# Causal attention and a sign-weight MLP on eight cores: products for the row maxima placed among the score products, with a new step order

### What is the reference?

```python
def block(x):                                   # x: 4 x 1024 x 128
    q, k, v = split(layernorm(x) @ c_attn_w.T + c_attn_b)       # 16 heads of width 8
    q, k = rope(q @ q2l_w.T + q2l_b), rope(k @ kv2l_w.T + kv2l_b)   # to width 32
    v = v @ kv2l_w.T + kv2l_b
    att = softmax(mask((q @ wqk_w.T + wqk_b) @ k.T * 32 ** -0.5))  # causal
    x = x + (att @ v @ l2o_w.T + l2o_b) @ cproj_w.T + cproj_b
    h = layernorm(x)
    h = relu(s0 * [h, -h] @ signs(k0)) * 2      # 256 -> 512
    h = relu(s1 * h @ signs(k1)) * 2            # 512 -> 512
    return x + s2 * h @ signs(k2)               # 512 -> 128
```

### What does the change do?

The matmuls of a B step now come from a generator. Of the two steps behind an S, those B steps whose head is on other rows than the two heads of S (heads 2 and 3 beside 0 and 1, and the reverse) are riders: their matmuls are issued between those of S, placed by a count of columns already issued. 45 of the 84 B steps become riders. The heads of B come in the order 2, 3, 0, 1, the list of steps is new, three new steps H are one dummy matmul of 512 columns each, and two spreads of a bias over a tile move from VectorE to ScalarE.

```diff
@@ -92,9 +92,11 @@
     return [(h, piece) for piece in pieces for h in HEADS]
 
 
-HEADS = (2, 0, 3, 1)
+HEADS = (2, 3, 0, 1)
 JOBS = [[max_jobs(g, half) for half in range(2)] for g in range(NG)]
 W_COLS = [[slice(0, HALF), slice(HALF, NQ)]] + [[slice(0, NQ)]] * (NG - 1)
+RIDERS = 2
+START_COLS = 5
 MLP_STEPS = ("turn_y", "project", "turn_xn", "layer0", "layer1", "layer1_end", "layer2")
 
 
@@ -102,21 +104,23 @@
 
 
 ORDER = """
-    C T:0 T:1 N L:0:q0:0 L:0:k0:0 J:q:1 J:q:0 L:0:k1:0 L:0:k1:1 L:0:q0:1 J:k:0 J:k:1 L:0:q1:0 L:0:k0:1 Q:0:0 L:0:q1:1 W:0:0 K:0:1 K:0:0
-    L:1:k0:1 L:1:k1:1 B:0:1:1 L:2:q:0 L:2:k0:0 B:0:1:2 B:0:1:3 W:1:0 B:0:1:4 L:2:q:1 M:0:0 L:2:k1:0 B:0:1:5 L:2:k0:1 B:0:1:6 B:0:1:7
...
-    S:0:0:0 R:0 B:1:1:3 S:0:0:1 B:1:1:4 W:2:0 Q:1:0 F:0 Q:2:0 M:0:1 S:0:1:0 S:0:1:1 B:1:1:5 B:1:1:6 B:1:1:7 V:0:0 V:0:1 Y:0 S:1:0:0
...
+    C T:0 T:1 N L:0:k1:0 L:0:q0:0 L:0:q0:1 J:k:1 J:q:0 J:k:0 L:0:q1:0 J:q:1 L:0:q1:1 L:0:k1:1 L:0:k0:0 L:0:k0:1 Q:0:0 W:0:1
+    K:0:0 W:0:0 Q:0:1 U:0 B:0:0:0 K:0:1 B:0:0:1 B:0:0:2 L:1:q:0 B:0:0:3 B:0:1:0 B:0:0:4 B:0:0:5 L:1:k1:0 L:1:q:1 H:0
+    L:1:k0:0 L:2:k0:0 B:0:0:6 B:0:1:1 B:0:0:7 U:1 B:0:1:2 B:0:1:3 H:1 L:1:k0:1 M:0:0 B:0:1:4 B:0:1:5 B:0:1:6 L:1:k1:1
+    L:2:q:0 W:1:0 B:0:1:7 B:0:1:8 L:2:k1:0 K:1:0 Q:1:0 F:0 K:1:1 B:0:1:9 B:0:1:10 L:2:q:1 L:2:k0:1 G B:0:1:11 L:2:k1:1
+    L:3:q:0 B:1:1:0 B:1:1:1 L:3:q:1 F:1 B:1:1:2 L:3:k0:0 B:1:1:3 L:3:k1:0 B:1:1:4 H:2 B:0:1:12 L:3:k1:1 B:0:1:13 L:3:k0:1
+    B:0:1:14 S:0:0:0 B:1:1:5 B:0:1:15 B:1:1:6 F:2 S:0:0:1 B:1:1:7 R:0 S:0:1:0 B:1:1:8 B:1:1:9 W:2:0 Q:2:0 S:0:1:1 B:1:1:10
...
+    B:2:1:13 S:2:1:1 B:2:1:14 V:2:0 B:3:1:0 B:3:1:1 S:2:2:0 S:2:2:1 B:2:1:15 B:3:1:2 V:2:1 R:2 S:2:3:0 S:2:3:1 B:3:1:3
+    B:3:1:4 M:2:1 V:2:2 S:3:0:0 B:3:1:5 S:3:0:1 B:3:1:6 B:3:1:7 V:2:3 B:3:1:8 S:3:1:0 B:3:1:9 Y:2 B:3:1:10 B:3:1:11 S:3:1:1
+    S:3:2:0 B:3:1:12 B:3:1:13 V:3:0 S:3:2:1 B:3:1:14 B:3:1:15 S:3:3:0 R:3 V:3:1 S:3:3:1 M:3:1 E:1 V:3:2 S:4:0:0 B:2:0:0
+    B:1:0:1 Y:3 V:3:3 S:4:0:1 B:1:0:2 B:1:0:3 S:4:1:0 E:2 E:3 M:1:0 P S:4:1:1 S:4:2:0 B:3:0:0 B:2:0:1 V:4:0 S:4:2:1 B:2:0:2
+    B:2:0:3 S:4:3:0 V:4:1 S:4:3:1 S:5:0:0 B:3:0:1 S:5:0:1 B:3:0:2 B:3:0:3 V:4:2 M:2:0 S:5:1:0 S:5:1:1 Y:4 V:4:3 M:3:0
+    S:6:0:0 S:6:0:1 E:4 V:5:0 V:5:1 Y:5 X:1:turn_y S:6:1:0 S:6:1:1 E:5 X:1:project S:7:0:0 S:7:0:1 V:6:0 V:6:1 Y:6 S:7:1:0
+    S:7:1:1 X:1:turn_xn E:6 V:7:0 V:7:1 E:7 Y:7 X:1:layer0 X:0:turn_y X:0:project X:1:layer1 X:1:layer1_end X:0:turn_xn
+    X:1:layer2 X:0:layer0 X:0:layer1 X:0:layer1_end X:0:layer2
 """
...
 """
 ON_DVE = {(0, "q0", 0), (0, "q0", 1), (0, "k0", 0), (0, "k0", 1), (1, "q", 1), (1, "k0", 1), (1, "k1", 1)}
 SUM_ON_DVE = {(0, "q0"), (0, "k0")}
@@ -156,6 +160,22 @@
     _bank = min(_free, key=lambda b: JOB_NO[LAST_JOB[b]] if b in LAST_JOB else -1)
     JOB_BANK[_step], JOB_BEFORE[_step] = _bank, LAST_JOB.get(_bank)
     LAST_JOB[_bank] = _step
+
+
+
+def beside(step):
+
+    at = STEPS.index(step) + 1
+    riders = []
+    for other in STEPS[at:at + RIDERS]:
+        if other[0] != "B" or JOBS[other[1]][other[2]][other[3]][0] // 2 == step[3]:
+            break
+        riders.append(other)
+    return riders
+
+
+BESIDE = {step: beside(step) for step in EXP_NO}
+RIDING = {rider for riders in BESIDE.values() for rider in riders}
 
 HALVES_DONE = (1, 0)
 
@@ -459,16 +479,56 @@
 
                 return tile[h * L:(h + 1) * L, columns]
 
+            def maxima(step):
+
+                g, half, k = step[1:]
+                h, pieces = JOBS[g][half][k]
+                if JOB_BEFORE[step]:
+                    pe.wait_ge(*job_left(JOB_BEFORE[step]))
+                job = bank[JOB_BANK[step]]
+                if k == 0:
+                    pe.wait_ge(mask_in, DMA)
+                    for chunk in range(half + 1):
+                        pe.wait_ge(k_hi_kept[g][chunk], 1)
+                    pe.wait_ge(of_half(q_hi_kept[g], half), 1)
+                place = 0
+                for i, k0, w in pieces:
+                    masked, end = k0 + w == (i + 1) * SPAN, (i, k0, w) == pieces[-1]
+                    last = nc.tensor.matmul(job[:, place:place + w], rows(q_hi[g], h, slice(i * P, (i + 1) * P)),
+                                            rows(k_hi[g], h, slice(k0, k0 + w)), start=True, stop=True, skip_group_check=True)
+                    if end and not masked:
+                        last.then_inc(job_filled, 1)
+                    yield w
+                    if masked:
+                        last = nc.tensor.matmul(job[:, place + w - SPAN:place + w], rows(u_b, h, slice(0, P)), rows(w_b, h, slice(0, SPAN)),
+                                                start=False, stop=True, skip_group_check=True)
+                        if end:
+                            last.then_inc(job_filled, 1)
+                        yield SPAN
+                    place += w
+
+            def products_of(step):
+
+                _, pieces = JOBS[step[1]][step[2]][step[3]]
+                return sum(2 if k0 + w == (i + 1) * SPAN else 1 for i, k0, w in pieces)
+
             pe.wait_ge(warm_set, 1)
             warm_up(WARM_UP[0])
 
             for step in STEPS:
                 what = step[0]
+                if what == "B":
+                    if step not in RIDING:
+                        for _ in maxima(step):
+                            pass
+                    continue
                 if step in JOB_NO:
                     if JOB_BEFORE[step]:
                         pe.wait_ge(*job_left(JOB_BEFORE[step]))
                     job = bank[JOB_BANK[step]]
-                if what == "C":
+                if what == "H":
+                    warm_up(1)
+                elif what == "C":
                     pe.wait_ge(first_in, DMA)
                     for operand, w in enumerate((wq_first, wk_first)):
                         last = nc.tensor.matmul(job[:, operand * 2 * P:(operand + 1) * 2 * P], w[:, :],
@@ -527,23 +587,6 @@
                         last = nc.tensor.matmul(job[:, t * P:(t + 1) * P], xt[n][:, t * P:(t + 1) * P], w_qkv[:, 2 * C:3 * C],
                                                 start=True, stop=True)
                     last.then_inc(job_filled, 1)
-                elif what == "B":
-                    g, half, k = step[1:]
-                    h, pieces = JOBS[g][half][k]
-                    if k == 0:
-                        pe.wait_ge(mask_in, DMA)
-                        for chunk in range(half + 1):
-                            pe.wait_ge(k_hi_kept[g][chunk], 1)
-                        pe.wait_ge(of_half(q_hi_kept[g], half), 1)
-                    place = 0
-                    for i, k0, w in pieces:
-                        last = nc.tensor.matmul(job[:, place:place + w], rows(q_hi[g], h, slice(i * P, (i + 1) * P)),
-                                                rows(k_hi[g], h, slice(k0, k0 + w)), start=True, stop=True, skip_group_check=True)
-                        if k0 + w == (i + 1) * SPAN:
-                            last = nc.tensor.matmul(job[:, place + w - SPAN:place + w], rows(u_b, h, slice(0, P)), rows(w_b, h, slice(0, SPAN)),
-                                                    start=False, stop=True, skip_group_check=True)
-                        place += w
-                    last.then_inc(job_filled, 1)
                 elif what == "M":
                     g, half = step[1:]
                     for n in range(half, 2 if g else half + 1):
@@ -566,12 +609,30 @@
                         wait_banks(S_BANKS[hp])
                     wait(pe, exp_done, m - len(S_BANKS) + 1)
                     heads = (2 * hp, 2 * hp + 1)
+                    riders = [[JOBS[r[1]][r[2]][r[3]][0], maxima(r), products_of(r)] for r in BESIDE[step]]
+                    row_free = [0] * HG
+                    run = 0
+
+                    def ride(now):
+
+                        for rider in list(riders):
+                            h, products, left = rider
+                            first = rider is riders[0]
+                            if now + START_COLS < row_free[h] or not first and (left == 1 or riders[0][0] == h):
+                                continue
+                            row_free[h] = max(row_free[h], now) + next(products) + START_COLS
+                            rider[2] -= 1
+                            if rider[2] == 0:
+                                riders.remove(rider)
+
                     for j, q0, w, diagonal, place in DUOS[half][n]:
                         keys, queries = slice(j * P, (j + 1) * P), slice(q0, q0 + w)
                         for keys_of, queries_of in ((k_hi, q_hi), (k_hi, q_lo), (k_lo, q_hi)):
                             for h, b in zip(heads, S_BANKS[hp]):
                                 nc.tensor.matmul(bank[b][:, place:place + w], rows(keys_of[g], h, keys), rows(queries_of[g], h, queries),
                                                  start=keys_of is k_hi and queries_of is q_hi, stop=False, skip_group_check=True)
```

(32 more changed lines are left out.)

### What did one profiled run look like?

One profiled execution on the slowest core, in us unless ns is written; L12 is line 12 of the kernel. 1 busy time (PEld: TensorE's weight loads), 2 busy tenths in 40 slices (PEclk: granted clock), 3 DMA queues, 4 the chain that ended last, 5 costly groups with the idle time before them and its releaser, 6 DMA issues.

```text
span 132.1 us, 4034 instructions; the slowest of 8 cores (128.7 to 132.1 us)
## 1 busy us (share of the span) xinstructions
PE 123.3 (93%) x1702; PEld 81.5 (62%) x1702; DVE 82.9 (63%) x182; ACT 72.7 (55%) x121; POOL 60.0 (45%) x64
## 2 busy tenths in 40 slices
PE   6999997999999999999999798999999999789891
PEld 2446654362224678766578476867768787579780
DVE  0562678957799737986488769957743423465521
ACT  0413765146772535993789738635868769422320
POOL 8440499979999998370398930005000002011000
PEclk9999998656885569999999999999999999999999
DMA  4896006988100000000000000000000000000101
GB/s 114 164 303 202 2 0 90 233 243 293 42 0 2 5 0 2 5 0 5 0 5 0 5 0 5 0 5 0 5 0 5 5 5 0 2 5 0 40 0 40
DMA packets 3793, 6.05 MB, mean 46 GB/s; under 512 B 416, under 2 KB 2336, under 8 KB 3776
## 3 DMA queue, kind: packets, MB, share of 16 engines
q1 hardware_dynamic: 3008, 4.72, 12.9%
q10 hardware_dynamic: 768, 1.08, 3.0%
HBM read 4.37 MB, written 0.26 MB: 35 GB/s over the span
## 4 chain that ended last, share of the span: by engine, by line
PE 81%; DVE 10%; ACT 5%; issue 2%; ACTq 0%; DVEq 0%
PE psum L573 13%; PE psum L595 12%; PE psum L540 10%; PE psum L673 5%; PE psum L450 5%; PE psum L506 5%; PE psum L579 4%; PE psum L513 4%; DVE row_max L895 3%; DVE part_max L895 3%; ACT probs L769 3%; PE psum L696 3%; PE psum L502 3%; PE psum L543 3%; PE psum L527 2%
## 5 line engine op out<-in xcount | busy, mean ns | idle before, releaser
L769 ACT ACTIVATE probs<-psum 128x896 f32<-128x896 f32 (+2 forms) x48 | 36.8, 810 | 15.7 <-PE psum L579 12.6
L895 DVE TENSOR_REDUCE row_max<-psum 128x1 bf16<-128x512 f32 (+2 forms) x52 | 30.5, 645 | 6.3 <-PE psum L543 6.3
L540 PE MATMUL psum<-k_hi,q_hi 32*128 32x512 f16 (+1 forms) x96 | 28.1, 374 | 1.6 <-DVE row_max L895 0.6
L895 DVE TENSOR_REDUCE part_max<-psum 128x1 bf16<-128x512 f32 x32 | 20.8, 688 | 7.1 <-PE psum L540 7.0
L573 PE MATMUL psum<-q_hi,k_hi 32*128 32x256 f16 (+1 forms) x192 | 24.3, 250 | 0.6 <-ACT probs L769 0.5
L573 PE MATMUL psum<-q_lo,k_hi 32*128 32x256 f16 (+1 forms) x192 | 24.1, 247 | 0.0
L573 PE MATMUL psum<-q_hi,k_lo 32*128 32x256 f16 (+1 forms) x192 | 23.9, 247 | 0.0
L579 PE MATMUL psum<-shift,pack_masks 32*128 32x64 bf16 (+3 forms) x288 | 23.7, 219 | 0.0
L595 PE MATMUL psum<-probs,vg 128*32 128x256 f32 (+3 forms) x384 | 18.1, 329 | 0.0
L540 PEld LDWEIGHTS psum<-k_hi,q_hi 32*128 32x128 f16 x96 | 8.0, 93 | 13.6 <-DVE row_max L895 6.9
L579 PEld LDWEIGHTS psum<-shift,pack_masks 32*128 32x128 bf16 x288 | 14.7, 96 | 0.7
(11 more groups left out here) (125 smaller groups left out, 214.0 us busy)
## 6 DMA issues: line engine op xcount, KB each, us to landing
in_parts<-qk_parts SPq DMA_DIRECT2D x6, 192.0 KB, 4.2
cos_sin<-in_cos_sin SPq DMA_DIRECT2D x2, 512.0 KB, 10.0
pack_out<-in_out_w SPq DMA_DIRECT2D x1, 642.5 KB, 6.9
row_max<-in_row_max SPq DMA_DIRECT2D x4, 128.0 KB, 4.3
pack_proj<-in_proj ACTq DMA_DIRECT2D x1, 449.5 KB, 10.1
pack_bits<-in_bits SPq DMA_DIRECT2D x1, 448.0 KB, 7.5
x_keys<-in_x_keys ACTq DMA_DIRECT2D x2, 128.0 KB, 4.6
x_keys<-in_x_keys SPq DMA_DIRECT2D x2, 128.0 KB, 3.7
```

Source lines behind the costliest of these rows:

```text
L540: last = nc.tensor.matmul(job[:, place:place + w], rows(q_hi[g], h, slice(i * P, (i + 1) * P)), rows(k_hi[g], h, slice(k0, k0 + w)), start ...
L769: nc.scalar.activation(probs[duo % RING][:, 2 * hp:2 * hp + 2, 0:w], psum[:, S_BANKS[hp][0]:S_BANKS[hp][1] + 1, 0:w], ACT.Exp, scale=SCALE ...
L895: nc.vector.tensor_reduce(to, source, AX.X, ALU.max).then_inc(max_taken, 1)
```

### How fast was the old version?

| | |
|---|---|
| time, median of 3 runs | 134.01 us (133.82 to 134.22) |
| profiled execution, slowest core | span 132.1 us |
| TensorE busy | 123.3 us, 93% |
| VectorE busy | 82.9 us, 63% |
| ScalarE busy | 72.7 us, 55% |
| GpSimd busy | 60.0 us, 45% |
| reductions to row_max, x52 | 30.5 us, mean 645 ns |
| reductions to part_max, x32 | 20.8 us, mean 688 ns |
| exponentials, x48 | 36.8 us, mean 810 ns |

### Faster or slower?

The kernel now needs 3.9% less time.

The changed kernel takes 128.8 us (128.75 to 128.88, 4 runs) against 134.0 us before (133.82 to 134.22). The ratio is 0.9608, with a 95% interval of 0.9572 to 0.9643.

A forecast was written before the change was run, and what follows sets the result against it. TensorE was taken to bound the attention stage. From 134.0 us, 2.7 us net for hidden maxima products and 1.8 us for the clock were subtracted, giving 129.5 us, 8 times in 10 between 126.0 and 133.5 us.

The forecast's parts named there:

- A third stream shares the array as the second does: Attention chain, 50 to 112 us: maxima steps beside score products on idle rows hide 55 to 60% of 7.1 us, about 4 us.
- A maxima product has 0.21 us to itself in the kernel before: TensorE in the attention stage: a maxima product of 512 columns was read as having about 0.21 us to itself.
- 1.3 of these 4 us come back as waits for VectorE: Attention stage: VectorE still does every reduction, nears 6.6 us in 8, and bank waits leave 2.7 us net of about 4.
- Denser products and the dummies hold the clock up between 40 and 48 us: Half-clock stretch, 40 to 48 us: more of it at the full level, worth at most 4 us, counted at 1.8 us.
- The bias spreads weigh nothing: The two moved bias spreads: short operations, counted at nothing.
- The tail is unchanged: Behind 112 us: no change from the kernel before.
- The way to a slower time: TensorE's in-order queue: a third of 45 riders wait 0.3 us each for a bank, 136.6 us; chance of slower 0.12.

The follow-up runs named there:

- the last experiment: The two bias spreads put back on VectorE, all else as in the changed kernel; 130.5 to 131.9 us, a ratio of 0.9764 to the kernel before.

### Why was the prediction right, and where it was not?

The prediction was 129.5 us, within 126.0 to 133.5 us, and faster by 4.5 us. Measured were 128.8 us and 5.2 us. The main cause of the gain is that maxima products run on rows of the array that the score products leave idle: 45 of 84 maxima steps are issued between score products of other heads. With this interleaving alone taken out, the kernel took 138.6 to 140.9 us; with the interleaving kept but each product put on rows in use, 136.0 to 137.9 us. Both are slower than the kernel before. The total came out near because errors of opposite sign met: the clock between 40 and 48 us, counted at 1.8 us, hardly rose, while the interleaving gave 2.7 to 3.9 us at a like clock where 2.7 us were counted, and the new order, which was counted at nothing by itself, gave 1.1 to 1.7 us. The closeness of the sum is partly luck.

- **A third stream shares the array as the second does, worth about 4 us.** Right as to what the array does: pairs of score products start every 0.11 us with or without maxima products beside them. On cores near full clock (a mean of 0.98 or more), interleaving is worth 3.9 us (125.6 to 121.7 us). From the first to the last exponential, cores near full clock take 62.4 to 62.6 us without it and 58.6 to 58.8 us with it (the latter in the kernel that leaves out the dummies, all of which stand ahead of the first exponential). At lower mean clocks the spans differ by 2.7 and 3.5 us.
- **A maxima product has 0.21 us to itself in the kernel before.** This reading was wrong. Two of them start 0.21 us apart there, at 67.00 and 67.21 us, but a pair of score products starts in between, at 67.10 us, and just before them a 512-column maxima product starts between pairs that keep their 0.11 us:

```profile
66.55 0.27 PE L573 MATMUL psum<-q_hi,k_lo 32*128 32x256 f16 x2
66.64 0.37 PE L540 MATMUL psum<-k_hi,q_hi 32*128 32x512 f16 x1
66.66 0.27 PE L579 MATMUL psum<-shift,pack_masks 32*128 32x256 bf16 x2
66.77 0.27 PE L573 MATMUL psum<-q_hi,k_hi 32*128 32x256 f16 x2
```

  About half of the maxima products behind the first exponential (58 or 59 of 116) already start amid score products there. With the new order but no interleaving it is 81 or 82 of 113, with interleaving 90 or 91. This may be why 45 steps of 0.11 to 0.32 us of products each bring only about 0.09 us a step (3.9 us by 45, an estimate).
- **1.3 of these 4 us come back as waits for VectorE.** This term was too large. The reductions were 10.1% of the chain of waits of the attention stage before and are absent from it after, although VectorE is busier (7.10 instead of 5.98 us in 8). The net is 3.9 us near full clock, and 2.7 us, the figure that was forecast, only on the cores at 0.953 to 0.962. The step from a busier engine to longer waits failed.
- **Denser products and the dummies hold the clock up between 40 and 48 us, worth 1.8 us.** This step failed. The clock there is 0.60 and 0.50 after, against 0.50 and 0.50 before (slowest cores). It rose ahead of 40 us instead: on the slowest core it was 0.57, 0.52, 0.81 and 0.81 in the four stretches from 24 to 40 us before and is 1.00 in each after. The first exponential still did not come earlier (43.2 to 46.1 us, before 39.5 to 43.9 us), with key projections of the last head group and folded weights moved ahead of it. The dummies have no part in it that shows: without them the kernel took 128.3 to 130.4 us, and spans at a like clock were 0.6 us shorter at most and 0.1 us longer.
- **What was missed about the clock** is larger than that term. The interleaving also keeps the stretch at the lower level short. Without it some cores have a mean clock of 0.89 over the span; the one that was profiled stays at half clock from 40 to beyond 64 us. With only the 28 later steps interleaved, cores with that mean came back in five of six executions. Such cores set times of 136 to 141 us. With only the 17 early steps interleaved no core had it in six executions, and the kernel took 130.3 to 132.1 us. So the early ones do this; why stays open.
- **The bias spreads weigh nothing.** Wrong. Put back on VectorE they made it 130.5 to 131.9 us, 1.0 to 1.2 us longer at a like clock. Where they stood before (61.5 us) they took 0.28 us each. In the new order they stand near 39 us, where VectorE is full and GpSimd works without a pause, and on core 0 they took 0.42 and 1.19 us, so that the next reduction came 1.4 us later.
- **The tail is unchanged.** Right: 20.4 us from the last exponential in both, 20.6 at most.
- **The way to a slower time**, products waiting in TensorE's queue for a bank, did not come: idle time of weight loads for the maxima products that VectorE ended is 6.4 us after and 9.5 us before. (A third of 45 steps at 0.3 us each is 4.5 us, where 4.6 us was added.)

The new order by itself is worth 1.1 to 1.7 us at a like clock, with the dummies and moved spreads included. Its main part is to put the products where they can overlap: with the new order of heads the old list has 11 places that meet the condition, the new one 45. The old order with interleaving was not tried. As the spreads back on VectorE cost 1.0 to 1.2 us in the new order, that order without their move may be worth little; the two were not taken apart without interleaving.

### What carries over to other kernels?

Where products use a quarter of the array's rows, count the rows that stand idle beside each stretch, and interleave products of another kind there, not only of the same; check on the timeline that the pairs keep their pace. Look first which products overlap already because they stand next to each other in the list: only the others can be won. Compare cores at a like granted clock before reading a difference in the slowest core's time, since the same edit can act through both. Price an operation where it will stand, with what the other engines do there, and not where it stood.

### What did the runs show of the hardware?

- Without the interleaving, one execution of one program ran at a mean clock of 1.00 on one core and 0.888 on another (126.1 and 136.7 us), with the order and the instructions the same. In the changed kernel, cores at a mean of 0.953 to 0.962 took 125.4 us and cores near full clock 121.7 us (medians). On its slowest core the lower level came at about 41 us and lasted to about 51 us, and TensorE had been at full clock and busy 3.6 to 3.9 us of every 4 in the 20 us before the fall.
- Products on different rows overlap also when they are issued one step behind the other: the 512-column maxima product at 66.64 us in the kernel before starts between two pairs of score products that are 0.11 us apart. On the same rows they do not: with the riders on busy rows, a score product behind a 512-column rider started 0.21 us after its partner.
- The spread of a bias over 128x128 f32 on VectorE took 0.28 us in the kernel before and 1.19 us in the last experiment. The row of the kernel before (core 0):

```profile
L918 DVE TENSOR_SCALAR b_v_wide<-pack_ident,pack_proj x1: 282/282/282, 61.7 to 61.7; 128x128 f32<-128x128 f32 x1
```

GpSimd did nothing at that time. In the experiment (core 0) GpSimd's timeline around 39.3 us was:

```profile
38.11 2.27 POOL L448 TENSOR_TENSOR k_lo<-rope1k,k_hi 128x512 f16<-128x512 f32 x2
```

VectorE's operation ends at 40.46 us, 0.08 us after GpSimd's pair at 40.38 us. Over the eight cores 15 of the 16 spreads end 0.08 to 0.09 us after the end of one of GpSimd's long operations (1.1 to 1.3 us each). One of them, on core 6, lasted from 38.79 to 41.55 us, past the ends of two GpSimd operations at 39.13 and 40.25 us, until a third ended at 41.47 us. The sixteenth started right behind it and took 0.28 us, as in the kernel before. The Trainium skill, "SBUF — State Buffer", "Summary: rules for kernel authors", says that with VectorE in its two-port mode the engine that issues second is blocked until the other's operation finishes. The rows agree in where the operations end; no run isolates it.
